# Order of work in the join stage of a graph-and-experts layer: gates, scale, slots

### What is the reference?

```python
xn = layernorm(x)                                  # 6250 nodes x 256
x = x + graph_attention(xn, edges) + linear_attention(xn)
h = layernorm(x)
logits = h @ gate_w + gate_b                       # 16 experts
topk_vals, topk_idx = top_k(logits, 2)
topk_w = softmax(topk_vals)
moe = sum_k topk_w[k] * expert[topk_idx[k]](h)     # 256 -> 512 -> 256
y = h + moe
x = x + layernorm(y) * gamma + beta
```

### What was edited?

TensorE does all turns and gates of group g first, and then mixes tiles 2 to 6 of group g + 1; before, a mix stood between turn and gates. VectorE computes the scale of the next group (`invert`) right after the mask of both choices is ready, not after the end of `choose`. The slots and the softmax shares are computed ahead of the wait for landed scatters, and behind that wait only the copies that overwrite what the scatters read. ScalarE stages tiles 0 to 2 of a group before the next square root, 3 and 4 after it, and 5 and 6 between the tiles of the next group.

```diff
--- before.py
+++ after.py
@@ -1467,11 +1467,12 @@
 
                             for i in range(G):
                                 turn(g, i)
-                                if left > 0 and i + 2 < G:
-                                    mix(g + 1, i + 2)
                                 if i > 0:
                                     gates(g, i - 1)
                             gates(g, G - 1)
+                            if left > 0:
+                                for i in range(2, G):
+                                    mix(g + 1, i)
                             if left > 1:
                                 mix(g + 2, 0)
                                 mix(g + 2, 1)
@@ -1511,27 +1512,32 @@
                             act.activation(row2[:, i, :], acc_f[:, bass.ds((g * G + i) * ROW, C)], ACT.Identity,
                                            bias=off[:, i:i + 1], scale=rs[:, i:i + 1]).then_inc(row2_ready, 1)
 
-                        def group(g, more):
+                        SOON, LATER = G // 2, G - 2
+
+                        def group(g, first, more):
                             act.wait_ge(scaled, g + 1)
                             normed(g, 0)
                             normed(g, 1)
                             for i in range(G):
+                                if not first and LATER + i < G:
+                                    stage_(g - 1, (LATER + i,))
                                 if i + 2 < G:
                                     normed(g, i + 2)
                                 act.wait_ge(row2_turned, g * G + i + 1)
                                 act.copy(row2T[:, i % 2, :], bank[2 + i % 2][:, 0:C]).then_inc(row2T_ready, 1)
+                            stage_(g, range(SOON))
                             if more:
                                 root(g + 1)
-                            stage_(g, range(G // 2 + 1))
+                            stage_(g, range(SOON, LATER))
                             act.wait_ge(e_in, g + 1)
                             act.activation(gap[:, :], gap[:, :], ACT.Exp).then_inc(e_out, 1)
-                            stage_(g, range(G // 2 + 1, G))
 
                         root(0)
-                        group(0, True)
+                        group(0, True, True)
                         with act.Fori(1, GROUPS - 1) as g:
-                            group(g, True)
-                        group(GROUPS - 1, False)
+                            group(g, False, True)
+                        group(GROUPS - 1, False, False)
+                        stage_(GROUPS - 1, range(LATER, G))
 
                     @block.gpsimd
                     def _(pool):
@@ -1661,11 +1667,8 @@
                                 dve.wait_ge(masked, 2)
                             chosen.done(dve.tensor_tensor(both[:, 0:G, :], one[:, 0, :, :], one[:, 1, :, :], ALU.add))
                             dve.sem_inc(both_ready, 1)
-                            if not starts(g):
-                                for i in range(G):
-                                    dve.wait_ge(sent[i], 32 * g + COUNTED)
-                            for q in range(2):
-                                chosen.go(dve.tensor_copy(stage_x[:, :, q, C], dest[:, :, q]))
+                            if not last_group:
+                                invert(g + 1)
                             dve.wait_ge(ranked, g + 1)
                             chosen.done(dve.tensor_tensor(place[:, :, :], bank[6][:, 0:G * EXPERTS].rearrange("p (i e) -> p i e", e=EXPERTS),
                                                           over(carry[:, :], G), ALU.add))
@@ -1677,18 +1680,24 @@
                                 for q in range(2):
                                     dve.tensor_tensor(slot_f[:, q, G - 1:G], slot_f[:, q, G - 1:G], beyond[:, :], ALU.add).then_inc(masked, 1)
                                 dve.wait_ge(masked, 4)
-                            chosen.done(dve.tensor_copy(slot[:, :, :], slot_f[:, :, :]))
-                            chosen.done(dve.tensor_scalar(dest[:, :, :], dest[:, :, :], float(2 * P * G), None, ALU.add))
-                            dve.sem_inc(meta_ready, 1)
-
                             dve.wait_ge(e_out, g + 1)
                             chosen.done(dve.tensor_scalar(duo[:, 0, :], gap[:, :], 1.0, None, ALU.add))
                             chosen.done(dve.reciprocal(duo[:, 0, :], duo[:, 0, :]))
                             chosen.done(dve.tensor_tensor(duo[:, 1, :], duo[:, 0, :], gap[:, :], ALU.mult))
                             for q in range(2):
                                 chosen.go(dve.tensor_copy(share_f[:, bass.ds(g * G + q * TILES, G)], duo[:, q, :]))
-                            assert chosen.n == CHOICE, chosen.n
-                            chosen.at(chosen.base + CHOICE)
+
+                            if not starts(g):
+                                for i in range(G):
+                                    dve.wait_ge(sent[i], 32 * g + COUNTED)
+                            chosen.go(dve.tensor_copy(slot[:, :, :], slot_f[:, :, :]))
+                            for q in range(2):
+                                chosen.go(dve.tensor_copy(stage_x[:, :, q, C], dest[:, :, q]))
+                            dve.wait_ge(ch_dve, chosen.base + chosen.n)
+                            dve.sem_inc(meta_ready, 1)
+                            chosen.done(dve.tensor_scalar(dest[:, :, :], dest[:, :, :], float(2 * P * G), None, ALU.add))
+                            assert chosen.n == CHOICE + (0 if last_group else INVERT), chosen.n
+                            chosen.at(chosen.base + chosen.n)
 
                         share_f = share[:, :, :].rearrange("p q t -> p (q t)")
                         sweep(None, 0)
@@ -1699,7 +1708,6 @@
                             sweep(g, g + 1)
                             spread_of(g + 1)
                             choose(g)
-                            invert(g + 1)
 
                         group(0)
                         with dve.Fori(1, GROUPS - 1) as g:
```

### Where does the old version spend its time?

How to read it: one execution, slowest core, us unless ns; L and a number is a source line. 1 busy time by engine, 2 the same in 40 slices (tenths; PEclk the granted TensorE clock), 3 DMA queues, 4 the chain that set the end, 5 groups by cost and what they waited for, 6 DMA issues and landing times. The chain is left out here.

```text
span 1803.7 us, 34146 instructions
## 1 busy us (share of the span) xinstructions
PE 1501.3 (83%) x9917; PEld 1214.1 (67%) x9917; DVE 827.6 (46%) x2062; ACT 596.6 (33%) x1628; POOL 985.6 (55%) x979
## 2 busy tenths in 40 slices
PE   2896988888885999999999777543999999999774
PEld 2663545444454888877877666432999999999653
DVE  5685444434446565555554287650222222222265
ACT  1693222222222333323332055650333333333331
POOL 4365777777777777777777335452333333332000
PEclk8798999999998999999999887755999999999887
DMA  9666666666665545555555545436746678674353
GB/s 311 218 217 184 176 175 175 171 174 177 172 169 147 137 133 135 134 136 135 141 138 139 149 140 152 158 93 177 255 161 211 205 253 263 222 244 153 123 184 121
DMA packets 179791, 313.67 MB, mean 174 GB/s; under 512 B 24038, under 2 KB 119657, under 8 KB 179328
## 3 DMA queue, kind: packets, MB, share of 16 engines
q0 software_dynamic: 51872, 162.28, 32.3%
q1 hardware_dynamic: 125472, 148.21, 25.9%
q10 hardware_dynamic: 2400, 2.62, 0.5%
HBM read 315.57 MB, written 60.78 MB: 209 GB/s over the span
## 5 line engine op out<-in xcount | busy, mean ns | idle before, releaser
L735 POOL DMA_INDIRECT got<-table,idx x627 | 673.4, 1074 | 208.1 <-issue 145.7
L841 PE MATMUL bank<-got,onehot 128*128 128x264 bf16 x1881 | 293.0, 279 | 67.7 <-DMA got<-table,idx 66.0
L890 PE MATMUL bank<-region,kvz 128*128 128x264 bf16 x2352 | 306.4, 276 | 0.0
L841 PEld LDWEIGHTS bank<-got,onehot 128*128 128x128 bf16 x1881 | 172.8, 98 | 153.8 <-DMA got<-table,idx 97.3
L1926 POOL DMA_INDIRECT moe_d<-region,goal x114 | 111.9, 982 | 292.3 <-DVE region L1906 288.9
L890 PEld LDWEIGHTS bank<-region,kvz 128*128 128x128 bf16 x2352 | 226.9, 98 | 28.5
L1881 ACT ACTIVATE region<-bank,b1T 128x128 f32<-128x128 f32 x456 | 130.4, 368 | 337.9 <-PE bank L1837 337.9
L768 ACT CAST kvz<-bank 128x392 bf16<-128x392 f32 x256 | 124.5, 486 | 282.8 <-PE bank L879 282.0
L1906 DVE TENSOR_TENSOR region<-bank,b_bc 128x256 f32<-128x256 f32 x114 | 48.4, 425 | 329.0 <-PE bank L1847 329.0
L850 PE MATMUL bank<-kvz,region 128*128 128x512 f32 x392 | 183.5, 613 | 6.7 <-DVEq L966 6.4
L1556 POOL DMA_INDIRECT slots_x<-region,slot x98 | 97.5, 995 | 111.6 <-ACT region L1508 67.9
(11 more groups left out here) (292 smaller groups left out, 2077.5 us busy)
## 6 DMA issues: line engine op xcount, KB each, us to landing
region<-in_L_ffn_w SPq DMA_DIRECT2D x116, 512.0 KB
kvz<-in_L_ffn_w SPq DMA_DIRECT2D x112, 512.0 KB
region<-slots_x SPq DMA_DIRECT2D x114, 128.5 KB, 3.6
region<-xnT_d SPq DMA_DIRECT2D x98, 128.0 KB, 2.4
got<-table,idx POOLq DMA_INDIRECT x627, 3.3
region<-moe_d SPq DMA_DIRECT2D x5, 1792.0 KB, 9.9
table<-region SPq DMA_DIRECT2D x6, 1386.0 KB, 5.7
xnT_d<-xnT SPq DMA_DIRECT2D x49, 128.0 KB, 2.6
```

Of the source, the lines that this page charges most:

```text
L735: pool.indirect_dma_start(got[:, i, :, :].rearrange("p q c -> p (q c)"), None, table, bass.IndirectOffsetOnAxis(ap=idx[:, u, i:i + 1], axis=0)
L841: m = pe.matmul(bank[u][:, 0:ROW], onehot[:, i, :], got[:, i, q, :], start=i == 0 and q == 0, stop=i == SLICES - 1 and q == PARTS - 1)
L890: m = pe.matmul(bank[4 + u][:, 0:ROW], pair_counts[u][:, t, :], parts[:, t, q, :], start=t == 0 and q == 0, stop=t == TILES - 1 and q == P ...
```

### How fast was the old version?

| what | before |
|---|---|
| median of 3 runs | 1803.41 us (1802.33 to 1803.88) |
| the profiled execution's own time | 1805.25 us |
| its span in the profile | 1803.7 us |
| stretch of the scatters, 1062 to 1229 us: TensorE, VectorE, ScalarE, GpSimd busy | 94.1, 101.3, 91.2, 97.5 us of 167 |
| granted TensorE clock there | 0.70 |
| first scatter of groups 0 to 6 starts at | 1062.8, 1086.1, 1110.7, 1134.9, 1164.1, 1187.3, 1210.2 us |
| last scatter starts at | 1226.8 us |
| first expert matmul starts at | 1244.2 us |

### Faster or slower?

New time over old: 1.0097, so slower.

| what | before | after |
|---|---|---|
| median | 1803.41 us | 1819.99 us (1819.03 to 1823.88) |
| ratio, with its 95% interval | | 1.0097 (1.0079 to 1.0114); between the medians 16.6 us slower |
| the profiled execution's own time / its span | 1805.25 / 1803.7 us | 1823.88 / 1822.4 us |
| first scatter of groups 0 to 6 | in the table ahead | 1072.6, 1100.8, 1128.6, 1156.2, 1183.7, 1211.1, 1231.9 us |
| last scatter | 1226.8 us | 1248.5 us |

The last line is the best ruler: the instruction that ends the statistics of a group (`rs<-mv`) is one point of each cycle. The kernel before needed 22.3, 25.7, 24.2, 24.1 and 28.3 us from one to the next; the changed one 27.8, 27.8, 27.6, 27.5 and 27.4 us. Over the five cycles that is 124.5 against 138.2 us.

What follows compares the result with a forecast made beforehand. No engine full; a cycle of engines hands on seven-tile groups every 23 to 29 us. +6 opening, five cycles at +1, +1 shares, -5 long gap, -2 last group, +1 lower clock: about +6, 1809 us (1800 to 1816).

Steps and rivals of the forecast that it cites:

- The moved scale: Join stage: first normalised tile of the next group about 4.6 us after the variances instead of 9.0, 4.4 us earlier.
- Turns and gates: Join stage, first normalised tile to last copy: 8.2 us alone, about 10.5 with gates and two moved staging tiles.
- Mixes, sweep and statistics: Join stage after turns and gates: five tiles at 1.65 us and the statistics add 10 us to each cycle.
- The cycle: Join stage, one group to the next: 4.6 + 10.5 + 10 = 25.1 us against 24.2 in ordinary groups.
- The long cycle: The one long 29.2 us gap in the join stage, where a landing is waited for last: perhaps 5 us go.
- The opening: First group, sweep after the scale: 11.3 us, perfectly overlapped, becomes about 17; 6 us lost once.
- The late wait: Last group: slot arithmetic ahead of the wait for landed scatters takes away about 2 us.

### Why the prediction had the side right and the size wrong

The forecast was 1809 us with a range of 1800 to 1816, slower by about 6 us. The kernel took 1819.99 us, slower by 16.6 us (ratio 1.0097, 1.0079 to 1.0114).

**The main cause is that the mixes of tiles 2 to 6 stand behind all turns and gates of the group before.** Put back between turns and gates, with everything else of the change kept, the kernel took 1803.77 us beside 1804.39 us before. Moved alone, in the kernel before, it took 1833.34 us. The mixed term of tile 2 is what VectorE's sweep needs next, and in the changed kernel VectorE waits 5.4 to 6.3 us for it in each of the five cycles from one group's variances to the next. These cycles, 22.3 to 28.3 us before, became 27.4 to 27.8 us.

**The moved scale: right.** The forecast said that the first normalised tile of a group would come about 4.6 us after its variances; it came after 4.8 us (9.1 before).

**Turns and gates: nearly right.** Forecast 10.5 us with the two staging tiles, measured 10.9. The last group of the kernel before, from which the forecast took this price, had run them at a granted clock of 0.50, so the low level was in it.

**Mixes, sweep and statistics: the term that failed.** For what follows the turns the forecast took 10 us a cycle, five tiles at 1.65 us and the statistics, with nothing for the first mix, which VectorE must wait for before any of the five tiles. For mixes at the lower granted clock it booked one microsecond in the whole kernel. Measured were 11.8 us in a cycle: 3.0 for the first mix and 8.8 for tiles and statistics. At a granted clock of 1.00, the 2.4 GHz level, the same two parts took 1.6 and 8.2 us, 9.8 in all, so 10 us was the price at the full clock. But in each of the five cycles the first mix ran at 0.50, the 1.2 GHz level. This cost 1.8 us a cycle over the forecast, five times.

The kernel before has low stretches as well. In the cycle looked at, its clock was back at 1.00 6.9 us after the first normalised tile, with mixes between the turns; in the changed kernel it was at 0.50 through nearly all turns and gates and back 15.6 us after that tile, 4.7 us after the first mix began. With filler matmuls in TensorE's gaps and after the first turns, the granted clock stayed at 1.00 in a cycle that took 23.4 us where it had taken 27.5. The Trainium skill, "TensorE: Matmul & The Clock Gate", section "What's actually happening", says that the throttled state is the default and that activity releases it. The trace agrees in part: filler held the clock at 1.00 in some cycles, but in another it fell to 0.50 after TensorE had been busy for 8.9 of 9.0 us. The whole kernel with filler took 1816.39 us beside 1804.39 us before: that cycle took 26.0 us, one in which a staging copy waited for a late landing took 32.3, and the filler made the opening 2.6 us longer.

**The cycle: 25.1 us forecast, 27.5 measured.** Over five cycles the 2.4 us make 12, a little more than the whole miss of 11 us. Of the 2.4 us, 1.8 are the term above, 0.4 the turns and 0.2 the scale.

**The long cycle: right that it would go, without profit.** In one cycle of the kernel before, 28.3 us long, VectorE had waited 5.7 us for a landing; the forecast took 5 us off for it. It is 27.4 us now, because all cycles are that long. The forecast booked the 5 us beside a cycle of 25.1; at 27.5 next to nothing of them is left.

**The opening: right, a little too high.** The forecast lost 6 us once, in the first group, where sweep and turns had overlapped. Scale of group 0 to variances of group 1 went from 13.1 to 18.0 us, 4.9 more.

**The late wait: right in its mechanism.** With the slot arithmetic ahead of the wait for landed scatters, the forecast won about 2 us in the last group; GpSimd's gap fell from 5.21 to 3.10 us, and from the variances to the first scatter of that group 1.1 us were won. In the ordinary cycle that was looked at, VectorE did not wait for a landing at all, so nothing came of it there.

**Where the gain of the other half went.** With the mixes put back the other half is worth nothing that can be measured (ratio 0.9995, 0.9978 to 1.0012), and with grouped mixes about 13 us (1833.34 against 1819.99 us, each beside its own runs of the kernel before). With grouped mixes ScalarE is idle through the sweep, so three staging tiles are done before the variances come, the scale follows them early, and the turns start as soon as the first tile is normalised (4.8 us after the variances). With the mixes between the turns two things take this away. ScalarE's last copy ends as the variances come, so the staging tiles hold up the square root and the first normalised tile comes after 7.3 us. And the mix of tile 2, which stands ahead of the second turn, waits 2.99 us (0.20 before) for VectorE to read the bank that it writes into, which happened only 11.2 us after the variances (10.3 before). That stretch, from the first normalised tile to the next variances, grows from 14.9 to 16.6 us. The cycle is 23.9 us against 24.1.

**Open.** The order is the cause of the loss, but what it costs at an equal clock was not settled: filler in the interleaved order gave 1817.12 us beside 1807.45 us before, but stood in the way of the mixes and left the clock at 0.72 in the stretch that mattered. What brings the granted clock down in the turns, and what brings it back, no run isolates.

### What carries over to other kernels?

Before work of one kind is gathered on an in-order engine, ask which engine needs the results of each piece next. Here the interleaved mixes fed VectorE while ScalarE fed the turns, so two chains ran side by side; gathered, they ran one behind the other, although TensorE did the same work. And an interleaved piece can itself wait: a scale that was ready early gained nothing while a mix that waited for VectorE stood ahead of the second turn. Price each stretch of matmuls at the clock that was granted there, in every round of the loop: the first mix took 3.0 us at 0.50 and 1.6 us at 1.00, and the cycle 27.5 and 23.4 us.

A piece of waiting work (a staging copy that needs a landed scatter) that is put between two steps of a chain hands its wait to the whole chain. It cost nothing to be seen in the changed kernel; with filler on TensorE one such wait of 2.8 us stood at the start of a cycle of 32.3 us, where its neighbour took 23.3.

### What was not expected?

- Useless work made a cycle shorter: 26 extra matmuls of 512 columns in a group took the cycle of the changed kernel from 27.5 to between 23.1 and 23.4 us in three of five cycles. The same matmuls in the interleaved order made the cycle longer, 23.9 to about 26.5 us.
- Grouped mixes at a granted clock of 1.00 (23.4 us) are no slower than interleaved ones that run at 0.60 for 8 us of each cycle (23.9 us).
- A clock of 0.50 also came after 8.9 us of busy TensorE out of 9.0, in one cycle with filler.
- The landing of a scatter took 2.5 to 7.6 us in the changed kernel (median 2.7) and up to 8.7 us before. The odd long cycles, 28.3 us before and 32.3 us with filler, are those in which VectorE waited 5.7 and 3.8 us for a landing.
